# First attention layer: queries and keys as three one-pass products of high and low parts, with one wait per query bank

## The diff under test

The queries of all trips but the first, and all keys, are computed from parts: each operand is rounded to a high part (type float32r) and the rest is a low part, and the product is high x high + high x low + low x high, in 6 matmuls of 512 columns per bank where there were 2 float32 matmuls. ScalarE makes the high parts of the input (two copies of 128 x 1024) and of every weight block; GpSimd makes the low parts by subtraction. The queries now wait for the copy of the bank that they overwrite, not for all four. The load of a weight block waits for GpSimd's low part of the block before it in the buffer. Values, scores, outputs and the first trip of the queries stay in float32. The low input lies where the normalised input was, the high input in the region of the next layer's weights.

```diff
--- before.py
+++ after.py
@@ -113,6 +113,7 @@
 
 
         x = sb("x", [P, TT, DM])
+        x_low0 = Region(fixed.at, KT * TOK * 4).take("a0_x_low", [P, KT, TOK], F32R)
         xn = sb("xn", [P, TT, DM])
         xnT = sb("xnT", [P, KT, TOK])
         stats = sb("stats", [P, TT, 6])
@@ -141,6 +142,8 @@
         wq0 = [we.take(f"wq0_{u}", [P, KT, DH0]) for u in range(2)]
         wkv0 = [we.take(f"wkv0_{u}", [P, 2, KT, DH0]) for u in range(2)]
         wo0 = we.take("wo0", [DH0, HEADS0, DM])
+        w_high0, w_low0 = ([we.take(f"a0_w_{c}{u}", [P, KT, DH0], F32R) for u in range(2)] for c in ("high", "low"))
+        SPLIT_Q0 = HEADS0 - 2
         qT = w.take("qT", [DH0, SEQ])
         kT = w.take("kT", [DH0, SEQ])
         v0 = w.take("v0", [P, BATCH, ST, DH0])
...
@@ -263,12 +266,15 @@
         ffn0.gu = wo_.take("f0_shared_gate_up", [P, KT, CHUNKS0, 2 * P])
         ffn0.dn = wo_.take("f0_shared_down", [P, CHUNKS0 // 2, 2, DM])
         gu0 = wo_.take("f0_gate_up", [P, KT, ffn0.routed, PACK0])
-        eo0 = [wo_.take(f"f0_out{u}", [P, len(TILES0), DM]) for u in range(2)]
         ffn0.x = [w.take(f"f0_x_{c}", [P, KT, TOK], F32R) for c in ("high", "low")]
         ffn0.w = [[w.take(f"f0_w_{c}{u}", [P, KT, 2 * P], F32R) for u in range(2)] for c in ("high", "low")]
         ffn0.silu = [w.take(f"f0_silu{u}", [P, SEQ]) for u in range(2)]
         ffn0.h = [w.take(f"f0_h{u}", [P, SEQ]) for u in range(2)]
         routing(ffn0, w, wo_, 1)
+        here = wo_.at
+        eo0 = [wo_.take(f"f0_out{u}", [P, len(TILES0), DM]) for u in range(2)]
+        x_high0 = Region(here + DM * 4, KT * TOK * 4).take("a0_x_high", [P, KT, TOK], F32R)
+        assert here + DM * 4 + KT * TOK * 4 <= w_odd.end
         slotted(ffn0, w, CAP0)
         dn0 = [w.take("f0_down", [P, ffn0.routed, DM]), w.take("f0_down_tail", [P, ffn0.routed, DM])]
         gate0 = [w.take(f"f0_routed_silu{u}", [P, 2, CAP0]) for u in range(2)]
@@ -279,7 +285,7 @@
         w.at = here
         ffn0.taken = w.take("f0_taken", [P, 2, TT, DM])
         ffn0.s_w, ffn0.loads = s_wload, 8
-        ffn0.high0, ffn0.step0 = 0, 0
+        ffn0.high0, ffn0.step0 = SPLIT_Q0 + HEADS0, 0
         ffn0.put0, ffn0.kept0, ffn0.taken0 = 0, 0, 0
         ffn0.kept_all = 2 * 16 * ffn0.routed // 2
         ffn0.steps = [(0, 0, None), (1, 0, None), (0, 1, None), (1, 1, None), (2, 0, None), (2, 1, None)]
...
@@ -664,9 +670,12 @@
             for g in (ffn0, ex):
                 sp.dma_start(g.slot_rows.rearrange("(p s) d -> p s d", p=P), eo0[0][:, 0:1, :].broadcast_to([P, g.slots // P, DM])
                              ).then_inc(s_cleared, 16)
-            with sp.Fori(1, HEADS0 // 2) as i:
+            for u in range(2):
+                sp.wait_ge(s_q_mm, 2 * u + 2)
+                load_q(1, u)
+            with sp.Fori(2, HEADS0 // 2) as i:
                 for u in range(2):
-                    sp.wait_ge(s_q_mm, 4 * i + 2 * u - 2)
+                    sp.wait_ge(s_wl, 2 * i + u - 3)
                     load_q(i, u)
             sp.dma_start(wo0[:], t["L0_attn_Wo"].rearrange("(h p) d -> p h d", p=DH0)).then_inc(s_wo0, 16)
             with sp.Fori(1, HEADS0 // 2) as i:
@@ -981,6 +990,17 @@
 
             pool.wait_ge(s_const, 1)
             ln_rstd(0)
+            pool.wait_ge(s_wh, 1)
+            for k in range(KT):
+                pool.tensor_tensor(x_low0[:, k, :], xnT[:, k, :], x_high0[:, k, :].bitcast(F32), ALU.subtract)
+            with pool.Fori(1, HEADS0 // 2) as i:
+                for u in range(2):
+                    pool.wait_ge(s_wh, 2 * i + u - 1)
+                    pool.tensor_tensor(w_low0[u][:], wq0[u][:], w_high0[u][:].bitcast(F32), ALU.subtract).then_inc(s_wl, 1)
+            with pool.Fori(0, HEADS0 // 2) as i:
+                for u in range(2):
+                    pool.wait_ge(s_wh, SPLIT_Q0 + 2 * i + u + 1)
+                    pool.tensor_tensor(w_low0[u][:], wkv0[u][:, 0], w_high0[u][:].bitcast(F32), ALU.subtract).then_inc(s_wl, 1)
             pool.wait_ge(s_wo_mm, 4)
             ch.step(pool.memset(dn0[1][:], 0.0))
             ch.step(pool.memset(hid0[0][:, 1, :], 0.0))
@@ -1051,14 +1071,21 @@
             ln_turn(0, xn)
 
 
+            def split_product(o, u, b):
+
+                xs = slice(b * SEQ, (b + 1) * SEQ)
+                for k in range(KT):
+                    pe.matmul(o, w_high0[u][:, k, :], x_high0[:, k, xs], start=(k == 0), stop=False)
+                    pe.matmul(o, w_high0[u][:, k, :], x_low0[:, k, xs], start=False, stop=False)
+                    mm = pe.matmul(o, w_low0[u][:, k, :], x_high0[:, k, xs], start=False, stop=(k == KT - 1))
+                return mm
+
             def kv(n, i, u, b):
 
                 if b == 0:
                     pe.wait_ge(s_wkv0[u], 32 * i + 32)
-                for k in range(KT):
-                    mm = pe.matmul(bank[1][:], wkv0[u][:, 0, k, :], xnT[:, k, b * SEQ:(b + 1) * SEQ],
-                                   start=(k == 0), stop=(k == KT - 1))
-                mm.then_inc(s_k_mm, 1)
+                    pe.wait_ge(s_wl, SPLIT_Q0 + 2 * i + u + 1)
+                split_product(bank[1][:], u, b).then_inc(s_k_mm, 1)
                 pe.wait_ge(s_v, n)
                 for j in range(ST):
                     for k in range(KT):
@@ -1114,13 +1141,18 @@
 
             def queries(i):
                 for u in range(2):
-                    pe.wait_ge(s_wq0[u], 16 * i + 16)
+                    if early(i, 1):
+                        pe.wait_ge(s_wq0[u], 16 * i + 16)
+                    else:
+                        pe.wait_ge(s_wl, 2 * i + u - 1)
                     for b in range(BATCH):
-                        if not early(i, 1):
-                            pe.wait_ge(s_q_all, 4 * i)
-                        for k in range(KT):
-                            mm = pe.matmul(bank[2 * u + b][:], wq0[u][:, k, :], xnT[:, k, b * SEQ:(b + 1) * SEQ],
-                                           start=(k == 0), stop=(k == KT - 1))
+                        if early(i, 1):
+                            for k in range(KT):
+                                mm = pe.matmul(bank[2 * u + b][:], wq0[u][:, k, :], xnT[:, k, b * SEQ:(b + 1) * SEQ],
+                                               start=(k == 0), stop=(k == KT - 1))
+                        else:
+                            pe.wait_ge(s_q_all, 4 * i + 2 * u + b - 3)
+                            mm = split_product(bank[2 * u + b][:], u, b)
                         mm.then_inc(s_q_mm, 1)
 
             queries(0)
@@ -1767,7 +1799,32 @@
 
             ln_copy(0)
 
-            with act.Fori(0, HEADS0 // 2) as i:
+            def split_query(i, u):
+
+                act.wait_ge(s_wq0[u], 16 * i + 16)
+                act.wait_ge(s_q_mm, 4 * i + 2 * u - 2)
+                act.copy(w_high0[u][:], wq0[u][:]).then_inc(s_wh, 1)
+
+            def split_key(i, u):
+
+                act.wait_ge(s_wkv0[u], 32 * i + 32)
+                if early(i, 1):
+                    act.wait_ge(s_q_mm, 2 * HEADS0 - 2 + 2 * u)
+                else:
+                    act.wait_ge(s_k_mm, 4 * i + 2 * u - 2)
+                act.copy(w_high0[u][:], wkv0[u][:, 0]).then_inc(s_wh, 1)
+
+            act.wait_ge(s_xT0, 2)
+            act.wait_ge(s_xT1, 2)
+            for k in range(KT):
+                act.copy(x_high0[:, k, :], xnT[:, k, :])
+            with act.Fori(1, HEADS0 // 2) as i:
+                for u in range(2):
+                    split_query(i, u)
+            for u in range(2):
+                split_key(0, u)
+
+            def heads(i, last=False):
                 for u in range(2):
                     for b in range(BATCH):
                         n = 4 * i + 2 * u + b
@@ -1781,6 +1838,12 @@
                                            ACT.Exp, bias=nmax[:, j:j + 1], accum_out=rsum[:, j:j + 1]).then_inc(s_exp, 1)
                         act.wait_ge(s_pT_mm, 3 * n + 1)
                         act.copy(probT[:, 0:512], bank[0][:]).then_inc(s_pT0, 1)
+                    if not last:
+                        split_key(i + 1, u)
+
+            with act.Fori(0, HEADS0 // 2 - 1) as i:
+                heads(i)
+            heads(HEADS0 // 2 - 1, last=True)
 
             def wide_high(g, n):
```

More of the change, by code:

```diff
@@ L194, in build @@
         s_wload = sem("wide_weights_loaded")
-        s_wh, s_wl = sem("wide_weights_high_ready"), sem("wide_weights_low_ready")
+        s_wh, s_wl = sem("a0_or_wide_weights_high_ready"), sem("a0_or_wide_weights_low_ready")
         s_wgu, s_wsilu = sem("wide_gate_up_product"), sem("wide_silu_ready")
@@ L603, in build @@
         ffn3.share = [w.take(f"f3_share{u}", [P, SEQ]) for u in range(WB)]
-        ffn3.high0 = len(ffn0.pieces)
+        ffn3.high0 = ffn0.high0 + len(ffn0.pieces)
         ffn3.step0 = len(ffn0.steps)
```

## The program it belongs to

```python
def _L0_attn_ref(x, Wq, bq, Wk, bk, Wv, bv, Wo, bo):
    b, t, _ = x.shape
    h, dh = (N_HEADS, D_HEAD)
    scale = 1.0 / np.sqrt(dh).astype(np.float32)
    q = (x @ Wq + bq).reshape(b, h, t, dh)
    k = (x @ Wk + bk).reshape(b, t, h, dh).transpose(0, 2, 3, 1)
    v = (x @ Wv + bv).reshape(b, t, h, dh).transpose(0, 2, 1, 3)
    logits = jnp.einsum('bhtd,bhds->bhts', q, k) * scale
    mask = jnp.triu(jnp.full((t, t), -jnp.inf, dtype=x.dtype), k=1)
    weights = jax.nn.softmax(logits + mask, axis=-1)
    out = jnp.einsum('bhts,bhsd->bhtd', weights, v)
    out = out.transpose(0, 2, 1, 3).reshape(b, t, h * dh)
    return out @ Wo + bo
...
    x = x + _L0_attn_ref(_layernorm(x, axis=-1), L0_attn_Wq, L0_attn_bq, L0_attn_Wk, ...)
```

## Baseline

| what | value |
|---|---|
| time, median of 3 | 1772.1 us |
| profiled execution: its own time, its span | 1774.03 us, 1771.7 us |
| TensorE (PE) busy | 1577.6 us, 89% |
| VectorE (DVE) busy | 989.2 us, 56% |
| ScalarE (ACT) busy | 613.2 us, 35% |
| GpSimd (POOL) busy | 308.8 us, 17%; 5.58 us of it in the first 390 us |
| 0 to 100 us: PE, DVE, ACT busy | 80.66, 50.45, 7.99 us |
| 100 to 390 us: PE, DVE, ACT busy | 287.83, 180.94, 101.27 us |
| granted TensorE clock, 0 to 440 us, and 440 to 1640 us | 1.00, 0.92 of full speed |
| first key product (L1059) starts | 84.4 us |
| a record of a 512-column float32 product (L1122, L1059) issues every | 0.43 us, two per matmul |
| VectorE's copy of one query bank (L2193) | 1075 ns |
| a load of one query weight block | 128 KB, 2.1 us from issue to landing; the first one in the loop is issued at 20.97 us |

### Its profile

How to read it: one execution, slowest core, us unless ns; L and a number is a source line. 1 busy time by engine, 2 the same in 40 slices (tenths; PEclk the granted TensorE clock), 3 DMA queues, 4 the chain that set the end, 5 groups by cost and what they waited for, 6 DMA issues and landing times. The chain is left out here.

```text
span 1771.7 us, 20293 instructions
## 1 busy us (share of the span) xinstructions
PE 1577.6 (89%) x7447; PEld 1049.4 (59%) x7447; DVE 989.2 (56%) x1821; ACT 613.2 (35%) x1189; POOL 308.8 (17%) x217
## 2 busy tenths in 40 slices
PE   7899999999899767989885859899888899988998
PEld 3366676668666523565774335455565555555887
DVE  4566666640422689343441779999335677745444
ACT  0033333320121221202220369799143355543222
POOL 1000000000210300103003229668373000000000
PEclk9999999999899879989997869989989999999999
DMA  5200000400421400013543012222000233101112
GB/s 167 71 19 13 12 18 12 107 23 0 132 94 58 137 0 1 1 48 117 183 141 106 12 37 102 77 70 97 16 0 6 59 100 103 31 1 37 59 59 61
DMA packets 94429, 105.73 MB, mean 60 GB/s; under 512 B 13926, under 2 KB 78042, under 8 KB 94223
## 3 DMA queue, kind: packets, MB, share of 16 engines
q1 hardware_dynamic: 91278, 96.39, 17.9%
q0 software_dynamic: 3072, 8.30, 1.5%
HBM read 83.65 MB, written 14.81 MB: 56 GB/s over the span
## 5 line engine op out<-in xcount | busy, mean ns | idle before, releaser
L949 POOL TENSOR_TENSOR m_state_c<-m_state,m_c 128x1024 f32<-128x1024 f32 x64 | 152.0, 2377 | 100.3 <-DVE m_state L2610 82.9
L2610 DVE TENSOR_TENSOR_SCAN m_state<-m_decay,psum 128x512 f32<-128x512 f32 x128 | 149.0, 1207 | 14.9 <-POOL m_state_c L949 9.6
L2721 DVE TENSOR_REDUCE a_max_pieces<-psum 128x4 f32<-128x512 f32 (+2 forms) x176 | 107.7, 639 | 53.1 <-PE psum L1609 30.5
L2019 ACT ACTIVATE a_probT<-psum 128x512 f32<-128x512 f32 (+1 forms) x176 | 97.4, 559 | 90.4 <-PE psum L1636 86.9
L1491 PE MATMUL psum<-m_state_c,ident 128*128 128x512 f32 x256 | 122.7, 602 | 2.3 <-POOL m_state_c L949 2.3
L1032 PE MATMUL psum<-ones_bf,ident_bf 128*128 128x512 bf16 x399 | 99.7, 409 | 22.1 <-DVE var_eps L2105 4.9
L897 POOL TENSOR_TENSOR rstd<-var_eps,half_neg 128x4 f32<-128x4 f32 x18 | 20.2, 1121 | 440.4 <-DVE var_eps L2105 440.2
L1962 ACT ACTIVATE m_b_inputT<-m_dtuT,m_bcT 128x256 f32<-128x256 f32 x224 | 95.3, 496 | 2.4 <-PE psum L1483 2.2
L2325 DVE TENSOR_TENSOR f_h<-f_silu,psum 128x512 f32<-128x512 f32 (+1 forms) x46 | 31.5, 686 | 100.4 <-ACT f_silu L1799 99.7
L1606 PE MATMUL psum<-a_k_stack,a_q_stack 96*128 96x512 f32 (+1 forms) x176 | 82.5, 473 | 4.8 <-DMA a_k_stack<-a_k_low 4.3
L1032 PEld LDWEIGHTS psum<-ones_bf,ident_bf 128*128 128x128 bf16 x399 | 40.5, 104 | 76.9 <-issue 13.1
(11 more groups left out here) (402 smaller groups left out, 3294.3 us busy)
## 6 DMA issues: line engine op xcount, KB each, us to landing
f_fc<-in_L_ffn_fc_w_dram SPq DMA_DIRECT2D x16, 1024.0 KB, 7.8
m_c<-m_c_rows SPq DMA_DIRECT2D x32, 512.0 KB, 3.6
f_share<-f_share_rows SPq DMA_DIRECT2D x32, 256.0 KB, 3.2
f_out_rows<-f_out SPq DMA_DIRECT2D x16, 256.0 KB, 2.3
f_slot_rows<-f_out SPq DMA_DIRECT2D x1, 2560.0 KB, 9.6
f_rows_in<-f_slot_rows SPq DMA_DIRECT2D x10, 256.0 KB, 3.1
wq<-in_L_attn_Wq_dram SPq DMA_DIRECT2D x16, 128.0 KB, 2.1
wkv<-in_L_attn_Wk_dram SPq DMA_DIRECT2D x16, 128.0 KB, 2.2
```

Of the source, the lines that this page charges most:

```text
L949: pool.tensor_tensor(hc2[c][:], h2[c][:], c_wide[v][:].rearrange("p (b s) -> p b s", b=BATCH), ALU.mult).then_inc(s_hc, 1)
L2019: act.activation(probT3[n % 2][:, PROB3[i]:PROB3[i] + wide], bank[TURNED3[at % 3]][:, 0:wide], ACT.Exp).then_inc(s_exp3, 1)
L2610: ins = dve.tensor_tensor_scan(h2[c][:, b], dec2[c][:, b], bank[4 + 2 * c + b], 0.0, ALU.mult, ALU.add)
L2721: dve.tensor_reduce(max_of3[n % 2][:, int(diagonal), t_, heads[0]:heads[-1] + 1], o, AX.X, ALU.max).then_inc(s_max3, 1)
```

## Timing with the edit

The edit saved 1.3% of the run time.

The changed kernel takes 1747.14 us (median of 4 runs, 1744.17 to 1750.82) against 1771.77 us for the kernel before (median of 4 runs, 1770.93 to 1772.18). The ratio is 0.9865, with a 95% interval of 0.9847 to 0.9882: about 24.6 us less. The forecast was 1745.5 us. The profiled execution took 1750.82 us, with a span of 1749.1 us.

A forecast was written before the change was run, and what follows sets the result against it. TensorE was taken to set the time where the change acts. 1772.1 - 16 (queries) - 11.5 (keys) = 1744.6 us, put at 1745.5 for possible clock shifts in later stages; range 1737 to 1754.

The forecast's parts named there:

- a shorter query stage: Query products up to the first key product: 68.4 us against 84.4, 16 us less, with the bank waits gone.
- shorter key products: Key products: each bank takes 1.36 us instead of 1.72, 32 x 0.36 = 11.5 us less, all on the path.
- 0.9 us allowed for the later stages: Later stages only shift; their granted clock may move by a microsecond or two, so 1745.5 us instead of 1744.6.
- a new start-up stall of about 5 us: Before the first split query product: GpSimd starts the low input near 23.3 us, TensorE starts again near 29 us.
- the softmax chain does not fill what the keys give: Head loop: about 1 us of slack is left before the transposes, so the whole key gain is on the path.
- the way to end slower: Query stage: the stall drops TensorE's clock, 28 banks cost 38 us more, about 1783 us; chance of slower 0.03.

## Looking back

### Why the prediction was right

The forecast was 26.6 us less: 16 us from a shorter query stage and 11.5 us from shorter key products, with 0.9 us allowed for the later stages. The measured gain is 24.6 us by the medians and 22.7 us between the two profiled executions, all of it ahead of the output projection. Both mechanisms were right. Both terms were too large, 12.5 us and 10.7 us where 16 and 11.5 were forecast. That the median came within 1.6 us of the forecast all the same is in part luck: the four timed runs of the changed kernel lie between 1744.17 and 1750.82 us.

**The main cause.** TensorE sets the pace of both stages, and the change takes three things out of its time. (1) The bank waits: with nothing changed but the wait of each query bank for its own VectorE copy, all products still float32, the query stage was 10.8 us shorter and the kernel 9.8 us faster. (2) The keys: with the queries split but the keys in float32, the head loop (31 of the 32 key products) took 301.63 us, as before the change, and with the keys split 291.26 us. That is 10.4 us, and the first key product, which lies ahead of the loop, adds 0.3 us (with the bank waits in both kernels and float32 queries, the stage took 58.27 us with float32 keys and 57.95 us with split keys). (3) The split of the queries brings only 1.7 us: with the keys split and the queries in float32, the query stage took 57.95 us, and 56.24 us with both split. With float32 keys on both sides the same step brought 2.4 us. The parts give 10.8 + 10.4 + 0.3 + 1.7 = 23.2 us; the two traces differ by 22.7 us, since the first query product started 0.5 us later in the second.

**Right: a new start-up stall of about 5 us.** The prediction said that GpSimd could only start on the low part of the input after the first weight copy, and that TensorE would begin again 11.9 us after its first query product (at 29 us, counted from 17.1). It began 11.9 us after it, with a wait of 4.84 us for GpSimd. The subtraction of 128x1024 was put at 2.38 us by a row of a later stage, and takes 2.34 us here.

**Right: the softmax chain does not fill what the keys give.** The prediction read 1 us of slack before the transposes. It is 1.15 us after the change (1.13 us before), because the key copy on VectorE moved earlier together with the shorter product: it starts 2.12 us after the key product starts, where it was 2.46 us.

**The term that was too large: the query stage, by about 3.5 us.** From the first query product to the first key product it was 67.2 us before and 54.7 us after. The prediction let the split products issue at the full rate right after the stall; it named a lower clock only as the way to end slower, for the whole stage. A part of it came true: after 4.84 us of idle time TensorE's granted clock was 0.50 (1.2 GHz) for 4.4 us, ten products issued every 0.43 us, and that cost 2.0 us. The cause is the idle time: the clock fell in it, 2.3 us before the first split product. With the low part of the input made earlier the wait was 1.05 us, the clock stayed at 1.00, and the stage was 6.6 us shorter, of which 3.8 us are the wait. With the wait as long but filled by 21 bf16 matmuls, the first split product came just as late, and the products issued every 0.23 us. The Trainium skill, page "TensorE: Matmul & The Clock Gate", section "Part 1: The HAM clock gate (the "warmup" mystery)", says that an idle array falls back to 1.2 GHz and returns to 2.4 GHz under sustained work; by that rule, these traces agree, with 0.50 after 4.84 us of idle time and 1.00 after 1.05 us. A second part, 28 x 0.04 = 1.1 us, is the issue distance: a query bank took 1.40 us in the changed kernel, where 1.36 us had been taken from a product of a later stage. That makes 3.1 of the 3.5 us. Why a bank took 1.40 us there stays open. It took 1.37 us in the kernel with the filled wait, in the one with the early low input, and in the one with float32 keys, which had a stall of 5.43 us and the half clock behind it, so neither of these sets it.

**The key term was slightly too large.** A unit got shorter by 10.4/31 = 0.33 us, not 0.36. The split key product takes 1.47 us, not 1.36: the first matmul after the bf16 mask product takes 0.32 us to the next, where the others take 0.23. But the float32 one had taken 1.78 us, not 1.72, so most of this cancels.

**What the stall cost.** Shorter products alone would have been worth 28 banks x (1.72 - 1.40) = 9.0 us in the query stage. The stall of 4.8 us and the half clock of 2.0 us took all but 2.2 us of that, near the 1.7 us measured. The largest single effect of the change is the finer wait, which has nothing to do with the split.

**What stays unexplained.** The part of the kernel from the start of the output projection on, the same instructions in all seven profiled kernels, took from 1376.3 to 1384.7 us. The granted clock in single stretches there differs (0.96 in the kernel before against 0.98 with split queries and float32 keys, between 80 and 200 us after the projection's start), but its mean over the whole part does not order the times: it is 0.93 in the changed kernel, with 1384.0 us, and in the one with the filled wait, with 1376.3 us. What sets it was not tried. The variation is more than the size of the difference between the 22.7 us of the traces and the 24.6 us of the medians.

### What to carry to other kernels

When one change both shortens a product and refines a wait, price them apart: here waiting for the one bank that is overwritten, instead of for all four, gave 10.8 us by itself. Work that is added ahead of the first use of a new operand (here 4.65 us of GpSimd) should be released by its real input and not by the next thing the producer happens to signal; moving that one wait was worth another 6.6 us in the stage. And price a TensorE stall of this length with a slow stretch behind it (2.0 us here), or fill it with matmuls whose result nobody reads: that gave 2.7 us in the stage, with the stall still there.

### What the runs showed of the hardware beyond expectation

A TensorE that had just worked for 7.1 us at the full clock came back from only 4.84 us of idle time at half the clock for 4.4 us, so the stall cost 6.8 us instead of 4.8. In the kernel with split queries and float32 keys an idle time of 5.43 us was followed by only 3.3 us at half the clock. The split products, whose operands are float32r, issued every 0.23 us at the full clock (1.37 to 1.40 us for six) and every 0.427 us at the half clock: not quite twice. The Trainium skill, page "TensorE: Matmul & The Clock Gate", section "Wait — 56ns, not 53.3ns?", gives 215.7 and 426.7 ns for back-to-back matmuls of 512 columns. The half-clock figure agrees with the trace. So does the full-clock one for the 21 bf16 matmuls that filled the wait (4.70 us, of which the last takes 0.38, so 0.216 us from one to the next); for the float32r products the measured 0.23 us decides.
